# The root of 1 - a^2 in polar form in a gated complex recurrence followed by a mixture of experts

## What was changed

The root r of 1 - a^2 is taken as phase and amplitude. With a = |a| e^(ib) and T = tanh of half the doubled decay, 1 - a^2 is turned into sin b and T cos b: the modulus comes from their squares, the phase from an arctangent of sin b over (modulus + T cos b), and is added to the phase of the turn before one sine and one cosine are taken. The amplitude's logarithm is a sum of three terms (a quarter of the logarithm of the squared modulus, minus half the logarithm of 1 + T, the decay times the gates' sum), which TensorE adds in PSUM by products with diagonal matrices. The scan of the gates adds ones itself in place of a ramp. GpSimd's cross and turned_real go, and VectorE's turned_imag; |a| is an exponential on ScalarE. ScalarE's order of functions and sets, TensorE's order and the place of the masks change.

```diff
+            def amp_sum(i):                                   # TensorE
+                q = i % 2
...
+                pe.wait_ge((th_ready, tg_ready)[q], i + 2 - q)
+                pe.wait_ge(root_ready, i + 1)
+                pe.wait_ge(logs_ready, i + 1)
+                mm(amp_ps[q][:, :], quarter, modulus[q], True, False)
+                last = mm(amp_ps[q][:, :], less_half, tanh_a[q], False, i == OWN)
+                if i < OWN:
+                    pe.wait_ge(sums_ready, i + 1)
+                    last = mm(amp_ps[q][:, :], decays, gate_sum[q][:, 0:TOK], False, True)
+                last.then_inc(amp_full, 1)
...
-            for i in range(2, SLABS):
-                turn_in(i)
-            for i in range(2, SLABS):
-                gates(i)
-            for n in range(4):
+            turn_in(2)
+            amp_sum(0)
+            amp_sum(1)
+            turn_in(3)
+            gates(2)                                          # waits for amp_ready
+            gates(3)
+            for n in range(2):
                 mask_mm(n)
             hidden_rows(2)
-            for n in (4, 5):
-                mask_mm(n)
+            mask_mm(2)
+            amp_sum(2)
             hidden_rows(3)
-            for n in (6, 7):
+            amp_sum(3)
+            for n in range(3, 2 * PAIRS):
                 mask_mm(n)
...
+            def scaled_cos(i):                                # VectorE
+                tt(cos_b[i % 2], cos_b[i % 2], tanh_a[i % 2], ALU.mult).then_inc(cos_scaled, 1)
+            def squared_modulus(i):
+                tt(modulus[i % 2], modulus[i % 2], sin_sq[i % 2], ALU.add).then_inc(mod_ready, 1)
+            def root_sum(i):
+                tt(re[i % 2], re[i % 2], cos_b[i % 2], ALU.add).then_inc(root_added, 1)
+            def tangent(i):
+                tt(re[i % 2], re[i % 2], sin_b[i % 2], ALU.mult).then_inc(ratio_ready, 1)
...
+                link(stt(out=frac, in0=re[i % 2], scalar=-1.0 / (2 * math.pi), in1=turn[i % 2], op0=ALU.mult, op1=ALU.add))
+                link(ts(whole, frac, ROUND1, ROUND1, ALU.add, ALU.subtract))
+                link(tt(frac, frac, whole, ALU.subtract))
+                ts(whole.bitcast(I32), frac.bitcast(I32), 0x7fffffff, None, ALU.bitwise_and).then_inc(phases_ready, 1)
+            def factors(i):
+                link(stt(out=amp[i % 2], in0=tg[i % 2], scalar=1.0, in1=amp[i % 2], op0=ALU.add, op1=ALU.mult))
+                tt(im[i % 2], im[i % 2], amp[i % 2], ALU.mult).then_inc(factored, 1)
+                link(tt(re[i % 2], re[i % 2], amp[i % 2], ALU.mult))
...
+            def squares(i):                                   # ScalarE
+                fn(sin_sq[i % 2], sin_b[i % 2], ACT.Square)
+                fn(modulus[i % 2], cos_b[i % 2], ACT.Square).then_inc(squared, 1)
+            def root(i):
+                act.wait_ge(mod_ready, i + 1)
+                wait(act, slab_done, i - 1)
+                link(fn(modulus[i % 2], modulus[i % 2], ACT.Ln, bias=tiny[:, 0:1]))
+                fn(re[i % 2], modulus[i % 2], ACT.Exp, scale=0.5).then_inc(root_ready, 1)
+            def inverse(i):
+                link(fn(re[i % 2], re[i % 2], ACT.Ln))
+                fn(re[i % 2], re[i % 2], ACT.Exp, scale=-1.0).then_inc(inv_ready, 1)
+            def angle(i):
+                fn(re[i % 2], re[i % 2], ACT.Arctan).then_inc(angle_ready, 1)
...
             set_of("natural_log_exp_and_others")              # ScalarE's order for slabs 2 and 3
+            root(2)
+            root(3)
+            tanh_logarithm(2)
+            inverse(2)
+            tanh_logarithm(3)
+            inverse(3)
+            mask_parts(0)
             for i in (2, 3):
+                amplitude(i)
+            radius()
+            set_of("trig_and_small")
+            for i in (2, 3):
+                angle(i)
+            for n in (1, 2):
+                mask_parts(n)
+            own_waves_()
+            waves(2)
+            waves(3)
+            set_of("natural_log_exp_and_others")
+            for n in range(3, 2 * PAIRS):
+                mask_parts(n)
+            highs_of(SPLIT_AT[0])
             halves_of(SPLIT_AT[0])
...
-            for i in (0, 1):                                  # GpSimd
-                turned_real(i)
+            masks_low(range(2 * PAIRS))
             for n in SPLIT_AT[0]:
                 chunk_low(n)
-            cross(2)
-            masks_low(range(3), q_ready, 3)
-            cross(3)
-            masks_low((3, 4), q_ready, SLABS)
-            for i in (2, 3):
-                turned_real(i)
-            masks_low(range(5, 2 * PAIRS), mr_ready, SLABS)
             for b in range(2):
                 turned_back(b)
```

More of the change, by code:

```diff
@@ L124, in build @@
         gate_sum = [late[:, 512 * 12:512 * 12 + TOK + 1], late[:, 512 * 16:512 * 16 + TOK + 1]]
-        ramp = late[:, 512 * 17 + 1:512 * 17 + 1 + TOK]
-        ht = [tile(acts, 0), tile(acts, 1)]
+        tanh_a = [tile(acts, 0), tile(acts, 1)]
         tg = [tile(acts, 2), tile(acts, 3)]
         th = tile(acts, 4)
[L129 to L133, removed]
+        step = [tile(acts, 7), tile(acts, 8)]
+        sin_b = [tile(acts, 9), tile(acts, 10)]
+        cos_b = [tile(acts, 11), tile(acts, 12)]
+        modulus = [tile(acts, 13), tile(acts, 14)]
+        sin_sq = [tile(acts, 15), tile(acts, 16)]
+        turn = [tile(acts, 17), tile(acts, 18)]
+        re = [tile(acts, 19), tile(acts, 20)]
+        im = [tile(extra, 0), tile(extra, 1)]
+        amp = [tile(extra, 2), tile(late, 19)]
+        unused = [tile(extra, 3), tile(extra, 4)]
+        back = [tile(late, 24), tile(late, 25)]
+        quarter, less_half, decays = (late[:, 512 * 26 + P * j:512 * 26 + P * (j + 1)] for j in range(3))
         mask_t = [tile(late, 15)[:, 0:2 * P], late[:, 512 * 19 - REST:512 * 19]]
         mask_raw = [tile(late, 20 + i) for i in range(NMASK)]
-        a2, w_in_t = tile(late, 14), halves(tile(late, 15))
-        root, amp = [tile(extra, 0), tile(late, 19)], [tile(extra, 1), tile(late, 28)]
-        t1, t2, t3, t4 = (tile(extra, j) for j in range(2, 6))
+        w_in_t = halves(tile(late, 15))
         rad = tile(late, 0)
@@ L143, in build @@
         g = [p2, p4]
-        b1, b2_, b3, b4 = tile(late, 5), t4, tile(acts, 5), tile(acts, 6)
+        b1, b2_, b3, b4 = tile(late, 5), tile(extra, 5), tile(acts, 5), tile(acts, 6)
         hm = xt[0]
@@ L163, in build @@
         idle_w = sb("idle_w", [P, 512], F16)
-        half_decay, two_decay, less_decay, half_turns = (sb(n, [P, 1]) for n in (
-            "half_decay", "two_decay", "less_decay", "half_turns"))
-        half_pi, log_half, spare = sb("half_pi", [P, 1]), sb("log_half", [P, 1]), sb("spare", [P, 1])
+        decay, less_decay, half_turns = (sb(n, [P, 1]) for n in ("decay", "less_decay", "half_turns"))
+        half_pi, log_root, tiny, spare = (sb(n, [P, 1]) for n in ("half_pi", "log_root", "tiny", "spare"))
         inv_i, inv_f = sb("inv_i", [P, E], I32), sb("inv_f", [P, E])
@@ L187, in build @@
         ga_ps, gx_ps = bank_u, bank_r
+        amp_ps = (ga_ps, gx_ps)
         def shared_bank(s, up):
@@ L440, in gates @@
                     wait(pe, read, i)
+                    if i == 2:
+                        pe.wait_ge(amp_ready, 1 if gate else 2)
                     for k in range(KH):
@@ L824, in gate_sums, with next_after @@
                 dve.wait_ge(th_ready, i + 1)
-                wait(dve, mr_ready, i - 1)
-                dve.tensor_tensor_scan(gate_sum[i % 2][:, 1:TOK + 1], ones[:].to_broadcast([P, TOK]), th, 0.0, ALU.mult, ALU.add)\
+                wait(dve, amp_full, i - 1)
+                wait(dve, turns_ready, i - 1)
+                dve.tensor_tensor_scan(gate_sum[i % 2][:, 1:TOK + 1], ones[:].to_broadcast([P, TOK]), th, 0.0, ALU.add, ALU.add)\
                    .then_inc(sums_ready, 1)
-                t, turns = gate_sum[i % 2], sn[i % 2][:, 0, :]
+            def next_after(i):
@@ L830, in gate_sums @@
                 dve.wait_ge(sums_ready, i + 1)
-                link(tt(t[:, 1:TOK + 1], t[:, 1:TOK + 1], ramp, ALU.add))
-                if i == OWN:
[L833 to L854, removed]
@@ L873, in real_part @@
[L873 to L889, removed]
@@ L904, in turned_imag @@
-            def turned_imag(i):
-                s, c = sn[i % 2][:, 0, :], cs[i % 2][:, 0, :]
-                dve.wait_ge(fr_ready, i + 1)
-                tt(t3, root[i % 2], s, ALU.mult)
-                dve.wait_ge(fi_ready, i + 1)
-                link(tt(t4, quad[i % 2], c, ALU.mult))
-                tt(t3, t3, t4, ALU.add if i == OWN else ALU.subtract).then_inc(mi_ready, 1)
+                n = slice(i + 1, i + 2)
+                total = gate_sum[i % 2][:, TOK:TOK + 1]
+                stt(out=turns_sum[:, n], in0=total, scalar=half_turns[:, 0:1], in1=turns_after[:, i:i + 1],
+                    op0=ALU.mult, op1=ALU.add)
@@ new lines, in next_after, with step_turns @@
```

(289 more changed lines are left out.)

106 lines of the change are left out of this document (34 added, 72 removed).

## The computation

```python
gate_x = sigmoid(block_diag(xh, W_gx, b_gx)); gate_a = sigmoid(block_diag(xh, W_ga, b_ga))   # xh = layernorm(x) @ W_in + b_in
log_a_re = -8.0 * gate_a * softplus(a_real)
log_a_im = a_imag * gate_a
a    = exp(complex(log_a_re, log_a_im))
a_sq = exp(complex(2 * log_a_re, 2 * log_a_im))
xr, xi = split(xh, 2)
xc = sqrt(1.0 - a_sq) * complex(xr, xi) * gate_x
h  = linear_scan(a, xc)                       # h[t] = a[t] h[t-1] + xc[t], along the 2048 tokens
x  = x + layernorm(concat(h.real, h.imag) @ W_out + b_out)
x  = x + layernorm(mixture_of_experts(layernorm(x)))
```

## The kernel as it stood

| | |
|---|---|
| time, median of 2 runs | 278.68 us (273.49 to 283.88) |
| the profiled execution | 273.88 us, span of the slowest core 272.0 us |
| spans of the eight cores | 268.4 to 272.0 us, mean granted clock 0.875 to 0.900 |
| busy in the span: PE, DVE, ACT, POOL | 202.2 (74%), 171.6 (63%), 125.9 (46%), 148.0 (54%) us |
| DMA | 19.03 MB, mean 70 GB/s |

### Its profile

The page is one execution under the profiler, slowest core; times in us unless marked ns, Lnnn a source line. Parts: engine busy times, 40 slices in busy tenths (PEclk is TensorE's granted clock), DMA queues, the critical chain, the costliest instruction groups (busy, mean ns, idle before and its releaser), DMA issues. The chain is left out here.

```text
span 272.0 us, 2961 instructions; the slowest of 8 cores (268.4 to 272.0 us)
## 1 busy us (share of the span) xinstructions
PE 202.2 (74%) x959; PEld 132.5 (49%) x959; DVE 171.6 (63%) x351; ACT 125.9 (46%) x218; POOL 148.0 (54%) x135
## 2 busy tenths in 40 slices
PE   0779922692093744079988889999999999999990
PEld 0735401442061513045544557768666857776780
DVE  2487996999999999999868751362233114313235
ACT  1335678642947892060246948254633364302200
POOL 1150062388785248959767748489645866520412
PEclk9999975598569795556999999999999999999996
DMA  5868300004042212010320600825307030000002
GB/s 137 259 203 185 128 0 0 0 4 145 0 128 94 68 34 69 0 41 0 106 67 13 185 8 8 242 80 122 80 17 200 0 94 0 0 2 0 0 2 77
DMA packets 13905, 19.03 MB, mean 70 GB/s; under 512 B 2241, under 2 KB 10050, under 8 KB 13890
## 3 DMA queue, kind: packets, MB, share of 16 engines
q1 hardware_dynamic: 13170, 18.70, 24.1%
q10 hardware_dynamic: 720, 0.13, 0.3%
HBM read 18.31 MB, written 0.52 MB: 69 GB/s over the span
## 5 line engine op out<-in xcount | busy, mean ns | idle before, releaser
L1556 POOL TENSOR_TENSOR hid_lo<-tmp,hid_hi 128x512 fp32r<-128x512 f32 (+1 forms) x15 | 20.5, 1376 | 27.7 <-ACT hid_hi L1256 27.6
L1079 DVE TENSOR_TENSOR tmp<-tmp,bank_r 128x512 f32<-128x512 f32 (+1 forms) x12 | 8.2, 687 | 36.4 <-ACT tmp L1256 28.7
L389 PE MATMUL bank_yy<-late 128*64 128x256 f32 (+2 forms) x96 | 15.5, 382 | 21.1 <-ACT mask_main L1256 11.5
L389 PEld LDWEIGHTS bank_yy<-late 128*64 128x64 f32 x96 | 12.2, 182 | 25.7 <-issue 25.1
L1256 ACT ACTIVATE hid_hi<-tmp 128x512 fp32r<-128x512 f32 (+1 forms) x15 | 9.4, 633 | 25.6 <-DVE tmp L1087 25.5
L1556 POOL TENSOR_TENSOR raw<-raw,gu_hi 128x512 f32<-128x512 f32 (+1 forms) x16 | 20.5, 1300 | 1.4 <-ACT gu_hi L1256 1.4
L407 PE MATMUL bank_yy<-ident,late 128*128 128x128 f32 x32 | 7.8, 426 | 13.9 <-DVE late L819 13.9
L1256 ACT ACTIVATE late<-bank_yy 16x256 f32<-16x256 f32 (+2 forms) x16 | 9.2, 578 | 17.7 <-POOL mask_rest L1556 12.4
L389 PE MATMUL bank_u<-idle_w 128*128 128x512 f16 x57 | 16.4, 437 | 1.3 <-POOL rs L1556 1.3
L1556 POOL TENSOR_TENSOR var_eps<-mv,powers 128x2 f32<-128x2 f32 (+1 forms) x10 | 2.9, 290 | 26.0 <-DVE mv L807 26.0
L1101 DVE TENSOR_TENSOR lr_d<-bank_d,wrep 128x512 f32<-128x512 f32 x4 | 2.8, 692 | 20.5 <-PE bank_d L389 20.5
(11 more groups left out here) (329 smaller groups left out, 719.8 us busy)
## 6 DMA issues: line engine op xcount, KB each, us to landing
late<-in_x SPq DMA_DIRECT2D x4, 512.0 KB, 6.5
late<-in_w_gu SPq DMA_DIRECT2D x8, 256.0 KB, 3.0
raw<-in_w_gu SPq DMA_DIRECT2D x8, 256.0 KB, 3.0
late<-in_w_gu SPq DMA_DIRECT2D x8, 224.0 KB, 3.5
raw<-in_w_gu SPq DMA_DIRECT2D x8, 224.0 KB, 3.2
raw<-in_w_down SPq DMA_DIRECT2D x4, 256.0 KB, 3.5
raw<-in_w_qb SPq DMA_DIRECT2D x4, 224.0 KB, 3.5
raw<-in_s_qb SPq DMA_DIRECT2D x4, 224.0 KB, 3.7
```

The lines of the kernel that those rows point to most:

```text
L389: return nc.tensor.matmul(out, lhs, rhs, start=start, stop=stop, skip_group_check=True)
L1079: tt(t[0:m, :], t[0:m, :], bank_r[0:m, :], ALU.mult).then_inc(srep_taken, 1)
L1556: return nc.gpsimd.tensor_tensor(out, a, b_, op)
```

## Expected

VectorE limits the slabs; relieved, a ScalarE-VectorE chain (18 us passes, 4 us loads, about 15 us other, per pair) puts the own scan at 117 instead of 120.14 us; 273.5 - 3 = 270.5 us, range 263 to 278.

## Timing with the edit

The kernel now needs 0.56% less time.

The kernel took 273.05 us (median of 43 runs) against 275.14 us for the kernel before (median of 42). Some executions of either kernel fall into a slower state of the chip, 12 of the 42 before (283 us and more), so every ratio here compares the fast runs alone: medians of 274.6 us before and 273.05 us after, a ratio of 0.9944, 95% interval 0.9928 to 0.9961. The kernel is faster by about 1.5 us, far from the 28 us of work that VectorE lost. The profiled execution's slowest core spans 271.4 us (before: 272.0).

What follows compares the result with a forecast made beforehand.

Steps and rivals of the forecast that it cites:

- VectorE was the limit of the slabs: Where the change acts: VectorE busy 23.62 of 24.00 and 21.97 of 23.00 us, partly waiting for memory shared with GpSimd.
- some 25 us less work ahead of the scan: VectorE before the scan: some 25 us less, from about 18 passes no longer stretched (16 us) and the passes that go.
- seven a slab: GpSimd in the slabs: the change takes seven products and sums off each slab.
- little of it reaches the end: VectorE's some 25 us less should bring little, since the limit becomes a chain between ScalarE and VectorE.
- forecast at 117 us: Own slab's scan: 28 + 2 x 37 + 15 = 117 us, where it started at 120.14 before.
- a lump of about 15 us a pair: Slab pairs: VectorE steps, TensorE sums and waits for banks, on top of ScalarE's 18 us passes and 4 us loads.
- way to the other side: TensorE idles before the second pair's amplitude sum, nine products at half clock take twice 0.95 us: 279 us; over 2% slower 0.19.
- the last of the sum: After the own slab's scan: nothing is removed, the shift of about 3 us carries to the end, 273.5 - 3 = 270.5 us.
- The mechanism given: Masks pushed behind the last waves let GpSimd's weight remainders (5.48 us) stand ahead of its turning back, taking part of the gain.
- The start of the sum: Whole kernel before the change: 273.5 us, from which the shift of about 3 us is subtracted.
- The three table loads a pair: ScalarE, per pair of slabs: three table loads of 1.28 us each, 4 us.

## Afterwards

### Why the prediction was right or wrong

The change makes the kernel 0.6% faster (ratio 0.9944, about 1.5 us) although VectorE has 28 us less to do. The main cause is that the relief on VectorE turned into waits on a chain between ScalarE and TensorE: from the second slab's gate scan (the running sum of its gates) to the scan of the core's own slab VectorE's busy time fell from 88.3 to 60.9 us and the stretch only from 93.0 to 89.1. Shown by experiment is the largest single piece, about 7 us that come from the order of TensorE's instructions. The sums that give the amplitude stood behind a mask product, which waited for ScalarE, and behind the hidden rows of the last slab. With the sums of slabs 2 and 3 taken first and nothing else moved the kernel took 265.05 us (0.9683); with the sums given to VectorE, which idled there, 261.88 us (0.9578). The rest of the waiting, on ScalarE's passes and table loads, is read from the traces; no run tested it.

Point by point:

- That VectorE was the limit of the slabs and part of its time only stretching beside GpSimd: right. The prediction put some 25 us less work ahead of the scan; it was 27.4 us there (171.6 to 143.8 us in the whole kernel). Of GpSimd's products and sums it counted seven a slab that go; they are five (135 to 115 GpSimd instructions for four slabs), and no term of its sum uses the number. The Trainium skill, GPSIMD Engine Reference, section Specifications, says that GpSimd shares its SBUF interfaces with VectorE and names as contending the VectorE instructions in a 2-port mode or with two SBUF inputs. The traces agree: a 128x512 add of two SBUF tiles took 0.69 us alone and 1.57 us beside GpSimd.
- That little of it reaches the end, since the limit becomes a chain of ScalarE and TensorE: right. The own slab's scan was forecast at 117 us and stood at 117.55, 3.9 us sooner when measured from the second slab's gate scan, where 3 were forecast.
- What that chain is made of: named only as a lump of about 15 us a pair for VectorE's steps, TensorE's sums and the waits. No row gave that lump, so that the 117 us came out is in part luck. It hid a removable piece, 8.7 us in the second pair, which the diff's order of TensorE showed. The prediction did name this queue, but only in its way to the other side, as a reason for a slow clock, and put no price on the wait itself.
- The step that failed is the last of the sum: a shift of about 3 us carried whole to the end, 270.5 us. It said that the masks and the weights' remainders on GpSimd would take part of the gain, but subtracted nothing for it; the kernel got about 1.5 us faster, not 3. GpSimd's work took 2.1 of the 3.9 us again, between the own slab's scan and the statistics on the projection's output (9.78 us before, 11.84 after). GpSimd's remainders lay beside VectorE's scans, which took 2.38 and 2.48 us instead of 1.39 and 1.81. With the remainders moved into the stretch where VectorE idles the scans took 1.39 and 1.82 us again; that alone gave 271.55 us (ratio 0.9915, not clear of the 0.9944), and on top of the sums taken first it was worth 2.1 us of time (265.05 to 262.91). The mechanism given was also a queue (GpSimd late for the turning back), where those statistics in fact wait for VectorE itself, which is busy up to them without a gap, with slower instructions. The queue is there too: GpSimd's half of the first result turned back was ready at 124.7 us, VectorE's at 125.0, so that queue stood close behind.
- The start of the sum was off too: 273.5 us was the lower of two runs, where the comparable median of the kernel before is 274.6. The measured 273.05 us lies inside the range of 263 to 278.
- The way to the other side, TensorE at half clock for all nine products and 279 us: half right. The clock was at 0.50 (1.2 GHz) from 82 to 86 us, behind 13.5 us without work, and the mask product took 1.98 us against 1.08 at a clock of 1.00 with the sums taken first; from 86 to 94 us it was 0.94 already and the later pairs of products took 1.88 us. By these rows the slow clock cost about 2 us (0.9 on the mask product, about 1.2 on the first two amplitude products, which took 3.07 us together against 1.88), not 9. With the sums taken first the clock was 0.50 from 78 to 83 us as well, and the kernel was 7 us faster all the same.
- The three table loads a pair at 1.28 us each were right. The Trainium skill, ScalarE: Activation LUTs, section What ACT_TABLE_LOAD costs, gives the same 1283 ns for the load and 1380 ns of drain on top; in this trace the pass ahead of a load ends at 50.18 us, the load runs from 50.20 to 51.48 and the next function starts at 51.49, so a switch cost 1.3 us and the measurement decides.

The way to see the queue is in the Trainium skill, Perfetto Trace Analysis, section Optimization Strategy: look for the gaps on the engine whose time is to be cut, and find which instruction's signal ends them. Followed in the trace after the change it takes three steps: VectorE waits 22.0 us for ScalarE, ScalarE 13.5 us for two banks of TensorE, and TensorE stood idle for 13.5 us in front of an instruction that none of the waiting work needs. A gap is not its price: with the sums first in the order TensorE still waited 9.1 us there, for ScalarE, and 7 us of time were won.

### What to carry to other kernels

When work is taken off the busiest engine, write down for each step of what remains which engine does it and what stands ahead of it in that engine's program order; TensorE took its instructions in program order here, so one product that waits for something else holds back the one that is urgent. A sum that an idle VectorE can do in two passes is not better on TensorE: it was slower there even at the head of the queue (265.05 us against 261.88). And when work is moved off GpSimd's busy stretch to a later one, look what VectorE does there: here a scan took 2.38 us instead of 1.39, and an add of two SBUF tiles 1.57 instead of 0.69.

### What the runs showed of the hardware

- Not every VectorE instruction is stretched by GpSimd. Beside GpSimd's mask remainders at 111.6 us, the passes that read one tile from PSUM took 0.75 us as always, while an add of two SBUF tiles a little later took 1.23 us instead of 0.69. Two SBUF inputs are not needed for it: in the kernel before, a pass on a single SBUF tile (L843, 128x512) took 0.43 us at 29.76 us and 1.37 us at 66.31 us, beside GpSimd's turning. VectorE's timeline after the change:

```profile
111.98 0.74 DVE L952 SCALAR_TENSOR_TENSOR late<-bank_g,b_in,extra 128x512 f32<-128x512 f32 x1
...
114.07 1.23 DVE L961 TENSOR_TENSOR late<-late 128x512 f32<-128x512 f32 x1
```

- In all six profiles the slowest core is the one whose second gate scan starts last, and where the inputs were followed, they came late there: after the change VectorE's first work waits for its input until 7.92 us on the slowest core and until 5.36 us on the one that spans 267.4. In the profile after the change the second gate scan starts at 28.46 us on the core that spans 271.4 us and at 23.86 us on the other; before, 27.18 us on the core of 272.0 and 23.69 on the one of 268.4. The spread of 3.5 to 4.6 us between these cores is larger than what the change gained, so stages have to be compared from a common event of one core, and not from the start of the span.
